# Five layer norms: rows centred on ScalarE, and the inverse deviation applied by the turning product

## The edit

In five norms ScalarE writes mean minus value to x in two halves, right behind the root. VectorE works out the inverse deviation as before and then writes a diagonal matrix of its negative. The turn is a matrix product with that diagonal in place of a transposition. VectorE scales the rows of x in place behind its copy of xT, and the readers of x (the bias additions on GpSimd, and the residual of the second self-attention) wait for that. The table's dummy exponential comes behind the centring. The sixth norm keeps its form.

```diff
@@ -203,22 +203,23 @@
 
     CHAIN = 6
     HALF = DM // 2
-    NAMES = ("step", "dev_done", "normed", "turned", "x_front_done", "x_back_done", "whole_done")
+    NAMES = ("step", "dev_done", "normed", "centred", "inverse_ready", "scaled", "turned", "x_front_done", "x_back_done", "whole_done")
 
     def __init__(self, core, ctx, name, i, out_bank, turn_banks, out_done):
         self.core, self.nc, self.i = core, core.nc, i
         sb = lambda n, shape: ctx.enter_context(core.nc.sbuf_tensor(f"{name}_{n}", shape, F32))
         self.stats, self.mv = sb("stats", [P, 6]), sb("mv", [P, 2])
         self.neg_half, self.dev, self.rstd, self.newton, self.unused = [sb(n, [P, 1]) for n in ("neg_half", "dev", "rstd", "newton", "unused")]
-        self.step, self.dev_done, self.normed, self.turned, self.x_front_done, self.x_back_done, self.whole_done = core.norm_semaphores
+        self.step, self.dev_done, self.normed, self.centred, self.inverse_ready, self.scaled, self.turned, self.x_front_done, self.x_back_done, self.whole_done = core.norm_semaphores
         self.out, self.turn_banks = core.bank[:, out_bank, :], [core.bank[:, b, 0:self.HALF] for b in turn_banks]
         self.out_done = out_done
 
-        self.rows_done, self.rows_turned = [(a, 2 * (i + 1)) for a in (self.normed, self.turned)]
-
-    def rows(self, dve):
-
-        nc, x = self.nc, self.core.x
+        self.inverse = sb("inverse", [P, P])
+        self.rows_done, self.rows_scaled = (self.normed, 2), (self.scaled, i + 1)
+
+    def factor(self, dve):
+
+        nc = self.nc
         dve.wait_ge(*self.out_done)
         nc.vector.bn_stats(self.stats[:], self.out).then_inc(self.step, 1)
         dve.wait_ge(self.step, self.CHAIN * self.i + 1)
@@ -235,27 +236,54 @@
         nc.vector.scalar_tensor_tensor(out=self.rstd[:], in0=self.newton[:], scalar=1.5, in1=self.rstd[:],
                                        op0=ALU.add, op1=ALU.mult).then_inc(self.step, 1)
         dve.wait_ge(self.step, self.CHAIN * self.i + 6)
+
+    def diagonal(self, dve):
+        self.factor(dve)
+        dve.wait_ge(self.core.ident_loaded, 16)
+        self.nc.vector.tensor_scalar(self.inverse[:], self.core.ident[:], self.rstd[:, 0:1], -1.0, ALU.mult, ALU.mult).then_inc(self.inverse_ready, 1)
+
+    def scale_rows(self, dve):
+        x = self.core.x
+        dve.wait_ge(self.turned, 2 * (self.i + 1))
+        self.nc.vector.tensor_scalar(x[:], x[:], self.rstd[:, 0:1], -1.0, ALU.mult, ALU.mult).then_inc(self.scaled, 1)
+
+    def rows(self, dve):
+        nc, x = self.nc, self.core.x
+        self.factor(dve)
         for h in range(2):
             half = slice(h * self.HALF, (h + 1) * self.HALF)
             nc.vector.tensor_scalar(x[:, half], self.out[:, half], self.mv[:, 0:1], self.rstd[:, 0:1],
                                     ALU.subtract, ALU.mult).then_inc(self.normed, 1)
 
-    def root(self, act, after=None):
+    def ahead(self, act, function):
+
+        self.nc.scalar.activation(self.unused[:], self.mv[:, 1:2], function)
+
+    def root(self, act):
 
         act.wait_ge(self.step, self.CHAIN * self.i + 2)
         self.nc.scalar.activation(self.dev[:], self.mv[:, 1:2], ACT.Sqrt, bias=self.core.eps[:]).then_inc(self.dev_done, 1)
-        if after is not None:
-            self.nc.scalar.activation(self.unused[:], self.mv[:, 1:2], after)
+
+    def centre(self, act):
+
+        act.wait_ge(self.step, self.CHAIN * self.i + 2)
+        self.nc.scalar.activation(self.dev[:], self.mv[:, 1:2], ACT.Sqrt, bias=self.core.eps[:]).then_inc(self.dev_done, 1)
+        for h in range(2):
+            half = slice(h * self.HALF, (h + 1) * self.HALF)
+            self.nc.scalar.activation(self.core.x[:, half], self.out[:, half], ACT.Identity, bias=self.mv[:, 0:1],
+                                      scale=-1.0).then_inc(self.centred, 1)
 
     def halves(self, xT, h):
         return xT[:, h * KC // 2:(h + 1) * KC // 2, :].rearrange("p k n -> p (k n)")
 
     def turn(self, pe):
+        pe.wait_ge(self.inverse_ready, self.i + 1)
         for h in range(2):
-            pe.wait_ge(self.normed, 2 * self.i + h + 1)
+            pe.wait_ge(self.centred, 2 * self.i + h + 1)
             for k in range(KC // 2):
                 col = h * self.HALF + k * P
-                mm = pe.transpose(self.turn_banks[h][:, k * P:(k + 1) * P], self.core.x[:, col:col + P], self.core.ident[:])
+                mm = pe.matmul(self.turn_banks[h][:, k * P:(k + 1) * P], self.core.x[:, col:col + P], self.inverse[:],
+                               start=True, stop=True, skip_group_check=True)
             mm.then_inc(self.turned, 1)
 
     def front(self, act):
@@ -1086,7 +1114,7 @@
         pool.wait_ge(*self.before)
         nc.gpsimd.memset(self.Vmask[:], 0.0).then_inc(self.zeroed, 1)
         pool.wait_ge(*self.small.loaded)
-        pool.wait_ge(*norm_before.rows_turned)
+        pool.wait_ge(*norm_before.rows_scaled)
         nc.gpsimd.tensor_tensor(core.x[:], core.x[:], self.bo[:], ALU.add).then_inc(self.x_biased, 1)
         for w in range(self.W - 1):
             pool.wait_ge(self.inv_done, self.past + w + 1)
@@ -1267,7 +1295,7 @@
 
         return 5 if g == 0 else 0
 
-    def tensor(self, pe, cross):
+    def tensor(self, pe, cross, norm):
         core, bank, stream = self.core, self.core.bank, self.core.stream
         turned = bank[:, 2:4, :].rearrange("p a n -> p (a n)")
 
@@ -1346,6 +1374,7 @@
         for g in range(GROUPS):
             scores(g)
             if g == 0:
+                pe.wait_ge(*norm.rows_scaled)
                 core.residual(pe, bank[:, 7, :], True)
             if g + 2 < GROUPS:
                 project_queries(g + 2)
@@ -1826,7 +1855,7 @@
                 norm_f0.turn(pe)
                 core.busy(pe, 4, 3)
                 norm_f0.ready(pe)
-                attn1.tensor(pe, cross1)
+                attn1.tensor(pe, cross1, norm_f0)
                 core.busy(pe, 2, 11)
                 norm_a1.turn(pe)
                 core.busy(pe, 2, 3)
@@ -1840,23 +1869,27 @@
             @block.scalar
             def _(act):
                 attn0.scalar(act)
-                norm_a0.root(act, ACT.Exp)
+                norm_a0.centre(act)
+                norm_a0.ahead(act, ACT.Exp)
                 cross0.scalar_mixed_keys(act, range(1))
                 norm_a0.front(act)
                 cross0.scalar_mixed_keys(act, range(1, 2))
                 cross0.scalar(act)
-                norm_x0.root(act)
+                norm_x0.centre(act)
                 norm_x0.front(act)
                 ffn0.scalar(act)
...
-                norm_x1.root(act, ACT.Exp)
+                norm_x1.centre(act)
+                norm_x1.ahead(act, ACT.Exp)
                 norm_x1.highs(act)
                 norm_x1.whole(act)
...
@@ -1868,20 +1901,25 @@
...
-                norm_a0.rows(dve)
+                norm_a0.diagonal(dve)
                 norm_a0.back(dve)
+                norm_a0.scale_rows(dve)
                 cross0.vector(dve)
...
-                norm_x1.rows(dve)
+                norm_x1.diagonal(dve)
                 norm_x1.lows(dve)
+                norm_x1.scale_rows(dve)
                 ffn1.vector(dve)
                 norm_f1.rows(dve)
```

More of the change, by code:

```diff
@@ L1847, in _ @@
                 cross0.scalar(act)
-                norm_x0.root(act)
+                norm_x0.centre(act)
                 norm_x0.front(act)
                 ffn0.scalar(act)
-                norm_f0.root(act, ACT.Exp)
+                norm_f0.centre(act)
+                norm_f0.ahead(act, ACT.Exp)
                 norm_f0.front(act)
@@ L1854, in _ @@
                 cross1.scalar_keys(act)
-                norm_a1.root(act, ACT.Exp)
+                norm_a1.centre(act)
+                norm_a1.ahead(act, ACT.Exp)
                 norm_a1.front(act)
@@ L1870, in _ @@
                 attn0.vector_values(dve)
-                norm_a0.rows(dve)
+                norm_a0.diagonal(dve)
                 norm_a0.back(dve)
+                norm_a0.scale_rows(dve)
                 cross0.vector(dve)
-                norm_x0.rows(dve)
+                norm_x0.diagonal(dve)
                 norm_x0.back(dve)
+                norm_x0.scale_rows(dve)
                 ffn0.vector(dve)
-                norm_f0.rows(dve)
+                norm_f0.diagonal(dve)
                 norm_f0.back(dve)
+                norm_f0.scale_rows(dve)
                 attn1.vector(dve, cross1)
-                norm_a1.rows(dve)
+                norm_a1.diagonal(dve)
                 norm_a1.back(dve)
+                norm_a1.scale_rows(dve)
                 cross1.vector(dve, ffn1)
-                norm_x1.rows(dve)
+                norm_x1.diagonal(dve)
                 norm_x1.lows(dve)
+                norm_x1.scale_rows(dve)
                 ffn1.vector(dve)
```

## What the kernel has to compute

```python
def _layernorm(x, axis=-1, eps=1e-05):
    m = jnp.mean(x, axis=axis, keepdims=True)
    v = jnp.var(x, axis=axis, keepdims=True)
    return (x - m) / jnp.sqrt(v + eps)

x = _layernorm(x + _L0_attn_ref(x, ...))
x = _layernorm(x + _L0_xattn_ref(x, ctx_4096, ctx_4096, ...))
x = _layernorm(x + _L0_ffn_ref(x, ...))
x = _layernorm(x + _L1_attn_ref(x, ...))
x = _layernorm(x + _L1_xattn_ref(x, ctx_4096, ctx_4096, ...))
x = _layernorm(x + _L1_ffn_ref(x, ...))
```

## Where the time went without the edit

| | before |
|---|---|
| time, median of 3 runs | 367.39 us (367.07 to 386.89) |
| time of the profiled execution | 367.68 us |
| span of its slowest core | 365.3 us |
| TensorE (PE) busy | 342.5 us, 94% |
| VectorE (DVE) busy | 204.3 us, 56% |
| ScalarE (ACT) busy | 168.6 us, 46% |
| chain that ended last: PE, DVE, ACT | 81%, 7%, 4% |
| the chain at norm_f0: last product, stats, second half of x, turn, fillers, projection | 186.38, 187.55, 189.47, 190.07, 190.96, 191.63 us |

### One profiled run, no edit

The page is one execution under the profiler, slowest core; times in us unless marked ns, Lnnn a source line. Parts: engine busy times, 40 slices in busy tenths (PEclk is TensorE's granted clock), DMA queues, the critical chain, the costliest instruction groups (busy, mean ns, idle before and its releaser), DMA issues.

```text
span 365.3 us, 6157 instructions; the slowest of 8 cores (361.6 to 365.3 us)
## 1 busy us (share of the span) xinstructions
PE 342.5 (94%) x2476; PEld 252.3 (69%) x2476; DVE 204.3 (56%) x362; ACT 168.6 (46%) x327; POOL 37.8 (10%) x40
## 2 busy tenths in 40 slices
PE   6799999998999999977999999999997997999994
PEld 6699988786556568755765656676685864875682
DVE  0025344468668653783452374455555388788993
ACT  1123243248425254364221456544666775657650
POOL 0000000010000003232100222212202121100000
PEclk9899999999999999999999999999998999999998
DMA  6999999508827339996265676877635562379800
GB/s 203 303 352 300 300 271 301 178 3 258 301 106 280 138 159 336 232 243 235 69 230 174 231 223 222 246 264 253 211 122 188 143 261 57 117 263 311 288 4 29
DMA packets 24251, 76.75 MB, mean 210 GB/s; under 512 B 4240, under 2 KB 5008, under 8 KB 23840
## 3 DMA queue, kind: packets, MB, share of 16 engines
q1 hardware_dynamic: 24224, 76.36, 65.7%
HBM read 76.09 MB, written 0.26 MB: 209 GB/s over the span
## 4 chain that ended last, share of the span: by engine, by line
PE 81%; DVE 7%; ACT 4%; issue 3%; DMA 2%; POOL 1%; SPq 0%; DVEq 0%; ACTq 0%; POOLq 0%
PE banks L163 15%; PE banks L411 8%; PE banks L496 8%; PE banks L45 7%; PE banks L46 6%; PE banks L47 6%; PE banks L796 5%; DMA w_raw<-in_weights_dram 2%; PE banks L177 2%; PE banks L442 2%; PE banks L178 2%; PE banks L184 2%; PE banks L480 2%; PE banks L1584 1%; PE banks L1322 1%
## 5 line engine op out<-in xcount | busy, mean ns | idle before, releaser
L110 DVE TENSOR_TENSOR w_lo<-w_raw,w_hi 128x1024 fp32r<-128x1024 f32 (+1 forms) x59 | 68.9, 1203 | 29.8 <-ACT w_hi L101 29.8
L101 ACT CAST w_hi<-w_raw 128x1024 fp32r<-128x1024 f32 (+1 forms) x59 | 58.9, 1036 | 1.6 <-PE banks L184 1.4
L163 PE MATMUL banks<-w_raw,xT 128*128 128x512 f32 (+1 forms) x152 | 53.3, 496 | 0.1
L163 PEld LDWEIGHTS banks<-w_raw,xT 128*128 128x128 f32 x152 | 27.7, 190 | 17.8 <-issue 14.8
L411 PE MATMUL banks<-xT,w_raw 128*128 128x128 f32 x256 | 31.6, 284 | 3.0 <-DMA w_raw<-in_weights_dram 3.0
L411 PEld LDWEIGHTS banks<-xT,w_raw 128*128 128x128 f32 x256 | 31.3, 201 | 4.1 <-DMA w_raw<-in_weights_dram 3.2
L496 PE MATMUL banks<-l0a_u,w_raw 128*128 128x512 f32 x64 | 28.6, 592 | 0.0
L190 PEld LDWEIGHTS banks<-still 128*128 128x128 f32 x160 | 20.6, 205 | 3.1 <-issue 1.9
L190 PE MATMUL banks<-still 128*128 128x128 f32 x160 | 21.2, 289 | 1.1 <-DVE still L652 1.1
L496 PEld LDWEIGHTS banks<-l0a_u,w_raw 128*128 128x128 f32 x64 | 12.1, 189 | 13.0 <-issue 12.5
L664 DVE TENSOR_TENSOR l0a_qT_lo<-banks,l0a_qT_hi 128x512 fp32r<-128x512 f32 x7 | 4.8, 692 | 25.8 <-ACT l0a_qT_hi L595 25.8
(11 more groups left out here) (220 smaller groups left out, 646.1 us busy)
## 6 DMA issues: line engine op xcount, KB each, us to landing
w_raw<-in_weights_dram SPq DMA_DIRECT2D x125, 512.0 KB, 6.3
w_raw<-in_weights_dram SPq DMA_DIRECT2D x9, 256.0 KB, 8.7
f_b<-in_f_b_dram SPq DMA_DIRECT2D x2, 1152.0 KB, 12.3
l0a_xkT<-in_xkT_dram SPq DMA_DIRECT2D x4, 512.0 KB, 10.0
x_row<-in_x_row_dram SPq DMA_DIRECT2D x1, 1024.0 KB, 9.6
x_bo<-in_x_bo_dram SPq DMA_DIRECT2D x2, 256.0 KB, 10.3
xT<-in_xqT_dram SPq DMA_DIRECT2D x1, 256.0 KB, 3.1
x<-in_x_rows_dram SPq DMA_DIRECT2D x1, 256.0 KB, 15.7
```

The lines of the kernel that those rows point to most:

```text
L101: self.nc.scalar.copy(self.w_hi[:, m % HIGH_SLOTS, 0:w], self.raw[:, n % RAW_SLOTS, 0:w]).then_inc(self.hi_done, 1)
L110: self.nc.vector.tensor_tensor(*self.remainder(n), ALU.subtract).then_inc(self.lo_done["dve"], 1)
L163: mm = pe.matmul(out, x[:, k, :], self.stream.columns(blocks[k // per_block], col, col + n), start=start and k == 0, stop=stop and k == KC ...
```

## Timing with the edit

The kernel now needs 5.3% more time.

The changed kernel took 386.78 us (median of 4 executions, 386.25 to 387.26). The kernel before, run beside it, took 367.07, 367.39, 386.89 and 386.28 us. The ratio on record is 1.0533, with a 95% interval of 1.0487 to 1.0578, slower by over 2%. This ratio sets the two changed executions in which two cores of each die had a lower clock against the two of before at 367 us, and leaves out the four others, at 386.25 to 387.26 us, as disturbed.

What follows compares the result with a forecast made beforehand. The prediction took TensorE to bound the kernel (94% busy), idling through filler products at each norm until xT is complete. Its terms, 0.2 + 0.2 + 0.55 + 0.65 - 0.5, summed to +1.1 us: 368.5 us, range 367.0 to 369.8.

Steps and rivals of the forecast that it cites:

- Within 2%: Whole kernel: changed time within 2% of the kernel before, chance 0.98; faster or slower by over 2%, 0.01 each.
- The sum, +1.1 us: All five changed norms together: 0.2 + 0.2 + 0.55 + 0.65 - 0.5 = +1.1 us, slower.
- Four turning products end 0.55 us earlier, and norm_x0 gains 0.5: Turn in the norms: all four products run together, ending 0.55 us earlier; norm_x0, with no table load, gains 0.5 us.
- Behind the centring the table load ends later, and the front copy with it, +0.2 us in two norms: norm_f0 and norm_a1: load starts 0.9 us later, front copy ends at 191.6, projection starts 0.2 us later in each.
- +0.65 us in norm_x1: norm_x1: ScalarE makes all high halves first; they move from 313.94 to 314.6, costing 0.65 us.
- +0.55 us in norm_a0: norm_a0: a mask copy stands before ScalarE's front copy, so the delay costs 0.55 us.
- Scaling x and the bias on GpSimd fall in slack: Behind the turn: scaling x and the later bias on GpSimd fall in slack, with no term in the sum.

Runs made afterwards that it cites:

- second and third set: Both kernels run again unaltered: on chip 11 the changed kernel took 378.26 us, ratio 1.0008; on chip 3 386.07 us, beside 385.11 us of the kernel before.

## Afterwards

### Why the prediction was wrong

**The main cause of the measured 387 us is the clock granted to TensorE in those executions, not the change.** In the changed kernel's profile four of eight cores were granted 0.81 of 2.4 GHz from 11 to 172 us and ended at about 384 us; the four at full clock ended at 363.3 to 366.2 us, as the cores before the change did (361.6 to 365.3). The low stretch begins over 120 us before the first norm, and 19.7 of the 21.2 us between a low core and a full one had been lost when the first norm began, at 156.92 against 137.24 us. Run again on chip 11, the changed kernel and the kernel before took 378.26 and 378.7 us, a ratio of 1.0008 (0.9986 to 1.0030), both with 0.92 of the clock on average in that stretch on core 1. On chip 3 the kernel before took 385.11 us and the changed one 386.07. With the change's memory tiles alone allocated, and no instruction changed, the kernel before took 377.44 us on chip 11, at a ratio of 0.998. So neither the layout nor the code brings the low clock about. What decides which cores get it in which execution stays open; all four executions of the changed kernel in the first measurement had it on some cores. Two of four of the kernel before took as long, 386.28 and 386.89 us; the clocks of their cores are not on record.

The Trainium skill ("TensorE: Matmul & The Clock Gate", Part 1) describes a peak-current limiter that takes the clock to 13/16 (0.8125) when several cores of a die run dense products, and holds it while the load lasts. This case's trace agrees on the figure, 0.81. It differs on the extent, and the measurement decides: the Trainium skill speaks there of the whole die, and here cores 2, 3, 6 and 7 were at 0.81 while 0, 1, 4 and 5 stayed at 1.00.

**The base was taken for granted.** The prediction was 368.5 us, in a range of 367.0 to 369.8: a base of 367.39 us and a sum of the norms. One of the three times before was 386.89 us, and the range allowed nothing for that. This step of the prediction failed, and it accounts for the 18.3 us by which it missed: in the profiled execution the cores at 0.81 ended 17.7 to 21.5 us later than those at full clock. "Within 2%" was right for the change itself, and wrong for the recorded comparison.

**The sum, +1.1 us, was mis-sized as well; the norms cost next to nothing.** Term by term:

- "Four turning products end 0.55 us earlier, and norm_x0 gains 0.5." They start about as soon as foreseen (2.47 us behind the first filler product), but the prediction gave them the length of transpositions. Four transpositions of 128x128 float32 load their weights in 0.42 us, four products in 0.97 us, and they show as eight matmuls over 1.16 us. VectorE's copy of xT began 3.66 us into the stretch from the first filler product to the next projection, as before (3.65), and norm_x0 took 4.19 us, against 4.18. With transpositions put back, and the factor left out, the one norm without a table load went from 4.19 to 3.69 us: this is the 0.5 us that the prediction counted for norm_x0, and it was eaten by the second pass. The whole kernel took 376.64 us with it, against 378.26 of the changed kernel on the same chip; the stretches explain 0.9 us of that. The Trainium skill ("TensorE: Matmul & The Clock Gate", Terms) says that the transposing mode is four times faster for float32; the trace differs: the weight loads are 2.3 times faster (0.97 to 0.42 us), and the measurement decides.
- "Behind the centring the table load ends later, and the front copy with it, +0.2 us in two norms." The delay was real. In norm_f0 the load started 0.72 us later in the stretch (2.19 against 1.47 us; foreseen 0.9), and the copy ended 3.94 us into it, still before VectorE's at 4.08. The stretch grew by 0.01 us. Only with the products made shorter did the load hold the projection, at 4.00 us, and with the load moved behind the copies as well the stretch fell to 3.69.
- "+0.65 us in norm_x1." The high halves moved 0.40 us later in the stretch, and it grew by 0.05 us, from 4.08 to 4.13: the weight loads of the six filler products behind the turn held TensorE until 4.13 us before and 4.14 after in any case. The prediction looked at ScalarE's copies and not at what TensorE still had to do when they were over.
- "+0.55 us in norm_a0." It grew by 0.14 us, from 4.35 to 4.49. The mechanism was right: the front copy ended 4.44 us into the stretch, and with transpositions alone it still took 4.49 us, with the table load moved behind the copies as well 4.01. The size was not: the copy came 0.72 us later, but the key mixing behind the turn had held the projection until 4.35 before.
- "Scaling x and the bias on GpSimd fall in slack." This held: VectorE scaled x in 0.48 us, and no product of the residual waited in the chain.

In the order of norm_f0, norm_a1, norm_a0, norm_x1 and norm_x0 the five terms measure 0.01, 0.01, 0.14, 0.05 and 0.01 us, +0.2 us together, against +1.1 foreseen. The ratio of 1.0008 is 0.3 us of 378, with an interval of -0.5 to +1.1 us, so it is the stretches in the traces, and not the whole time, that tell the two sums apart. On a base of 367.39 us, +0.2 would have lain in the range, in part by luck, as every term was off and the delays and the gain partly cancelled.

### What to carry to other kernels

When one execution of a kernel lies 5% above the rest, put that into the range, and look at spans and granted clock core by core before a change is praised or blamed: a low stretch that begins before the first changed instruction is not what that instruction costs, and running both kernels again tells whether the rest of the change brings it about. Replacing a transposition by a product with a diagonal is not free in float32: here it doubled the matmul records and took back the 0.5 us that starting earlier had won. Two brakes behind one another hide each other: in one norm taking the product's second pass away gave 0.2 us, and the table load ahead of the copies as well 0.5 us, and where the moved table load then stood ahead of other work on ScalarE, 1.10 us of waiting came back.

### What the runs showed of the hardware

- The granted clock of one and the same program differed between sets and executions: 1.00 or 0.81 by pairs of cores in the first set, 0.92 on average on core 1 in the second (moving between 0.81 and 1.00), and 0.92 to 0.98 as the mean of a whole core's execution in the third. The kernel before took 367, 378 and 385 us. The second and third set had a chip each, so chip and set are not told apart.
- A low grant need not take in a die: cores 2, 3, 6 and 7 had it, cores 0, 1, 4 and 5 had not. Before the clock of core 2 fell, TensorE had been busy 9.91 of the first 11 us; on core 1, which kept 1.00, 9.77. When it rose again, between 170 and 171 us, core 2 was in cross-attention, and TensorE had been busy for all of the 10 us before. What sets the two kinds of core apart is not shown.
- ScalarE's Identity pieces overlap with the root ahead of them: the first started 0.20 us after it, though the root takes 0.29 us, and the two pieces of 128x256 took 0.82 us together.
- The diagonal of 128x128 took VectorE 0.29 us, and scaling 128x512 in place 0.48 us, against 0.99 us for the centring and scaling of two halves read from PSUM.
